# Experts: each round issues this expert's scatter first and the gather of the expert three ahead behind it

**Trace summary.** One profiled execution on the slowest core, in us unless ns is written; L12 is line 12 of the kernel. 1 busy time (PEld: TensorE's weight loads), 2 busy tenths in 40 slices (PEclk: granted clock), 3 DMA queues, 4 the chain that ended last, 5 costly groups with the idle time before them and its releaser, 6 DMA issues. The chain is left out here.

```text
span 2226.1 us, 99082 instructions
## 1 busy us (share of the span) xinstructions
PE 1958.5 (88%) x42171; PEld 1331.1 (60%) x42194; DVE 1359.7 (61%) x3275; ACT 826.6 (37%) x1694; POOL 767.5 (34%) x987
## 2 busy tenths in 40 slices
PE   6889888988859999999999999978788888888885
PEld 4544444444337777777777777756555666665663
DVE  3564556545666666666666666668655656666563
ACT  2222232223222222222222222225455656666563
POOL 1000000000022333333333333333347767677774
PEclk9799999999979999999999999989899999999998
DMA  7000000000111111211112111142379999999996
GB/s 288 1 1 0 0 0 0 0 0 17 41 27 24 23 25 21 26 22 25 23 22 26 21 25 22 23 98 86 127 184 231 236 231 242 240 244 236 231 242 119
DMA packets 95260, 191.96 MB, mean 86 GB/s; under 512 B 14424, under 2 KB 40448, under 8 KB 95216
## 3 DMA queue, kind: packets, MB, share of 16 engines
q1 hardware_dynamic: 65360, 119.27, 20.6%
q0 software_dynamic: 29184, 72.11, 16.2%
q10 hardware_dynamic: 672, 0.01, 0.0%
HBM read 127.39 MB, written 43.58 MB: 77 GB/s over the span
## 5 line engine op out<-in xcount | busy, mean ns | idle before, releaser
L860 PE MATMUL bank<-whi,hx 128*8 128x128 bf16 (+1 forms) x20480 | 486.8, 222 | 32.0 <-DVE hx L1039 13.9
L860 PEld LDWEIGHTS bank<-whi,hx 128*8 128x8 bf16 (+1 forms) x20480 | 362.5, 114 | 134.7 <-DVE hx L1039 129.8
L1741 PE MATMUL bank<-xgT,wgu_hi 128*112 128x256 bf16 (+1 forms) x1536 | 272.1, 279 | 69.2 <-DVE xgT L1860 58.9
L860 PE MATMUL bank<-wlo,hx 128*8 128x128 bf16 (+1 forms) x12288 | 309.2, 220 | 0.3 <-issue 0.3
L1700 POOL DMA_INDIRECT out_rows<-y,slot_tok x128 | 223.7, 1748 | 157.9 <-issue 115.6
L1052 POOL COPY xT<-hx 128x32 f32 x256 | 62.3, 243 | 527.3 <-DVE hx L1039 527.3
L843 PE MATMUL bank<-w_in,xc 128*128 (+1 forms) x528 | 230.1, 520 | 0.0
L1741 PEld LDWEIGHTS bank<-xgT,wgu_hi 128*112 128x112 bf16 (+1 forms) x1536 | 178.1, 122 | 85.1 <-issue 78.0
L860 PEld LDWEIGHTS bank<-wlo,hx 128*8 128x8 bf16 (+1 forms) x12288 | 214.5, 95 | 0.5 <-issue 0.5
L948 ACT ACTIVATE dr<-rT 128x32 f32<-128x32 f32 x256 | 67.8, 265 | 394.5 <-DVE rT L1024 394.5
L1741 PE MATMUL bank<-xgT,wgu_lo 128*112 128x256 bf16 (+1 forms) x768 | 213.5, 278 | 0.0
(11 more groups left out here) (274 smaller groups left out, 3707.7 us busy)
## 6 DMA issues: line engine op xcount, KB each, us to landing
wgu<-in_w_gate_up SPq DMA_DIRECT2D x64, 704.0 KB, 5.5
gseed<-parts SPq DMA_DIRECT2D x199, 96.0 KB
wdn<-in_w_down SPq DMA_DIRECT2D x64, 224.0 KB, 3.6
wdn<-in_w_down SPq DMA_DIRECT2D x64, 128.0 KB, 4.8
x<-in_x SPq DMA_DIRECT2D x4, 1024.0 KB, 14.5
hs_rows<-rows SPq DMA_DIRECT2D x16, 256.0 KB, 2.4
out_rows<-x SPq DMA_DIRECT2D x16, 256.0 KB, 2.3
w_in<-in_W_qkv SPq DMA_DIRECT2D x1, 3072.0 KB, 19.4
```

The source lines that it names most:

```text
L860: last = nc.tensor.matmul(into[32 * j:32 * j + rows, 0:P], hk, part[:, k, at:at + P], start=False, stop=(a + 1 == len(passes) and k == KC ...
L1741: last = nc.tensor.matmul(out, wgu_part[s][j][:, k, cols], xgT[:, i, k, :], start=(k == 0 and (i, j) == PARTS[0]), stop=(k == KC - 1 and ( ...
```

**Timings so far.**

| what | value |
|---|---|
| median time of 3 runs | 2232.3 us |
| the profiled execution: time, span | 2228.26 us, 2226.1 us |
| TensorE busy in the span | 1958.5 us (88%) |
| GpSimd busy in the span | 767.5 us (34%) |
| first and last gather instruction of the expert stage | 1601.0 us, 2187.9 us |
| first and last scatter instruction | 1630.1 us, 2215.8 us |
| 1900 to 2000 us: TensorE, VectorE, ScalarE, GpSimd busy | 88.56, 61.65, 62.30, 71.10 us |
| 1900 to 2000 us: granted clock, DMA busy share | 1.00, 0.99 |
| weight load of gate and up: size, issue to landing | 704 KB, 5.5 us |

**Computes.**

```
E = 64; H = 512; I = 176; K = 8; CAP = 2 * N * K // E      # CAP = 256 slots per expert
buf = zeros((E, CAP, H)).at[flat_e, p].add(x[rows] * valid[:, None])    # gather of token rows
g = einsum('ech,ehi->eci', buf, w_gate)
u = einsum('ech,ehi->eci', buf, w_up)
y = einsum('eci,eih->ech', silu(g) * u, w_down)
y_tok = y[flat_e, p] * (topk_w.reshape(-1) * valid)[:, None]
return zeros((n, H)).at[rows].add(y_tok)                   # scatter-add of token rows
```

**Change tried.** Only the order of two calls in GpSimd's loop is exchanged. Before, round e issued the gather of expert e+3 and then the scatter of expert e. Now round e issues the scatter of expert e and then the gather of expert e+3. The first three gathers ahead of the loop stay as they are.

```diff
                 for e in range(RING - 1):
                     gather(e)
                 for e in range(E):
+                    add_rows(e)
                     if e + RING - 1 < E:
                         gather(e + RING - 1)
-                    add_rows(e)
                 for s in range(2):
                     for h in range(2):
                         pool.wait_ge(added[s][h], 16 * (E // 2))
```

**Predicted.** A two-expert loop through the late gather was to bound the expert stage: 19.8 us, with slower landing 10.1 us per expert against 9.27. Over some 60 experts, 2232 + 50 - 5 = 2277 us, range 2248 to 2305.

**Outcome.** Slower: a run takes 6.6% more time than it did.

The kernel after the change took 2383.2 us (median of 4 runs, 2371.8 to 2392.2) against 2234.4 us for the kernel before beside it: ratio 1.0657, 95% interval 1.0595 to 1.0719. That is 149 us more, 2.3 us for each of the 64 experts. The instructions are the same on every engine; only GpSimd's order differs.

What follows compares the result with a forecast made beforehand.

Steps and rivals of the forecast that it cites:

- the loop that sets the pace: Expert stage, scatter to the scatter two experts on: 19.8 us, 9.9 per expert, taken as 10.1 with slower landing.
- That the gather would come too late, and a loop take over: GpSimd's second gather, issued one round later, would land some 8 us late; a two-expert loop then sets the pace.
- The slack of about 1 us: Before the change, the second gather was issued 6.7 us ahead of its transposes, for a landing of 5.8 us.
- the scatters' backlog: Scatters ran about 5 us behind their y; the gathers' delay would take this up before the loop binds.
- The landing: Second gather, from issue to data there: 5.8 us, taken as 6.3 because gathers now fall into the 704 KB weight load.
- TensorE's gate/up and down matmuls to the next y: Loop term on TensorE, from the start of gate/up to the next y: 6.43 us.
- The wake-up from y to the scatter: Loop term between y and GpSimd's scatter: 0.3 us.
- GpSimd's issue: Loop term on GpSimd, from first scatter to second gather: 5.64 us.
- the transposes with the copies: Loop term between the gather's landing and gate/up, transposes and xT copies: 1.65 us.
- The 5 us that the vanished backlog was to give back at the end: At the kernel's end, scatters no longer running behind their y would save about 5 us.
- The way to the other side: Gathers land in 3.6 us, loop 17.7 us for two experts, old pace kept: 2226 us; chance faster 0.04, within 0.3% 0.07.

**Why the prediction was wrong.**

The forecast was slower, 2277 us (2248 to 2305); measured were 2383.2 us, 149 us slower instead of 45. The direction and the loop that sets the pace held; the size of the loop did not, because a part of the mechanism was left out of it: the wait lowers TensorE's clock. The loop runs from an expert's scatter over the gather behind it, TensorE and `y` to the scatter two experts on.

**The main cause of the outcome** is that every gather starts one GpSimd round later, behind a scatter that itself waits for a result of TensorE. TensorE then waits for gathers (86.5 us in all, 14.0 before), and a loop over two experts sets the pace: 23.4 us, 11.7 us per expert, where the stage before went at 9.27. That it is the late start of the gathers is shown by a run: the changed order with eight gather buffers instead of four, so that the gather behind the scatter is seven experts ahead, took 2233.1 us, the time of the kernel before (ratio 1.0002, 0.9975 to 1.0029).

**That the gather would come too late, and a loop take over:** right. The slack of about 1 us was there, the delay took up the scatters' backlog, and the scatters then waited mostly for `y` (286.7 of 331.5 us of GpSimd's idle time before them). Not foreseen was that only every second round waits (29 of 55).

**The landing, taken as 5.8 us and raised to 6.3 for the weight load beside it:** right, 6.31 us in the loop. With half of the gate/up weight load it was 4.88 us and the kernel took 2301.0 us. The Trainium skill, "Trainium Kernel Development and Optimization", Key Constraints, says that DMAs issued from SyncE's, ScalarE's and GpSimd's queues all run on the same 16 DMA engines and interleave; the run agrees.

**TensorE's gate/up and down matmuls to the next y, taken as 6.43 us:** this is the term that failed; it measured 8.50 us. It was read where TensorE hardly stands and its clock is full. After the change 27 of 55 gate/up passes were slow, and all 27 followed a wait for a gather (29 rounds waited): in the loops with a wait they took 6.17 us instead of 4.15 on average, with matmuls at a granted clock of 1.2 instead of 2.4 GHz for part of it. In one such round TensorE stood 1.80 us for the first half of the gather and 0.28 for the second, and the clock then was 0.50 for 6.8 us. The whole term rose by 2.07 us. With TensorE kept busy by twelve added matmuls per expert in its two standing stretches, 1 pass of 55 stayed slow. So the wait makes the clock fall, the slow matmuls make `y` late, and the late `y` makes the next gather late. The Trainium skill, "TensorE: Matmul & The Clock Gate", section "HAM oscillation — how this bites in real kernels", describes this pattern, a burst of matmuls that starts at half rate again after each wait for a DMA; this trace agrees in 27 of 29 waits. I left it out of the sum.

**The wake-up from y to the scatter, taken as 0.3 us:** 0.83 us behind the end of ScalarE's instruction (1.52 from its start), 0.5 us more. GpSimd's issue, and the transposes with the copies, were each 0.2 us more.

The terms add up: 2.07 + 0.53 + 0.21 + 0.19 and 0.05 for the landing are 3.05 us, on a loop of 20.3, so 1.5 us per expert, over 62 experts 94 us. The forecast of 2277 us becomes 2371 us, 12 us below the measured median and just below the lowest run (2371.8). Some 3 us of the rest is the backlog at the end (below); the remainder is not taken apart.

**How much the low clock costs:** an estimate is 1.7 to 2.0 us of each loop, 0.85 to 1.0 us per expert, some 53 to 62 us of the 149. It is read from loops with and without a slow gate/up pass inside one trace each (with the change alone 23.48 us against 21.75, the latter in two loops only), and it takes the other terms of the loop as fixed. No run shows it: none removed the low clock and left the rest as it was. Two runs tried. Twelve added matmuls per expert held the clock (1 slow gate/up of 55) and the kernel took 2368.4 us, but GpSimd's issue and the landing grew by 2.0 us in the same loop; the old order with the same twelve took 2313.4 us. Four added ones, in the gap of the copies, left 10 slow gate/ups of 55, and the kernel took 2357.3 us, a gain not clear of the intervals. So the clock's share of the 149 us stays open.

**The 5 us that the vanished backlog was to give back at the end:** 1.6 us. The last expert's first scatter was issued 5.7 us behind the start of its `y`, against 7.3 before.

**The way to the other side, gathers that land in 3.6 us:** its terms add up to 17.6 us, not 17.7, which changes nothing. It did not happen: the gathers' median landing was 6.2 us, not 3.6.

**What to carry to other kernels.**

When a transfer is moved behind an instruction that waits for a result, look for the loop that closes through it, and sum all of it, wake-ups too; the buffers ahead decide whether that loop binds. If it makes TensorE wait, look in the trace before for matmuls behind such a wait, and price those of the loop by them: here the three gate/up passes behind a wait took 5.7 to 5.8 us, the others 4.15. Before an order is blamed, move the same transfer earlier with more buffers and the same order: one run tells order from distance.

**What the runs showed of the hardware.**

GpSimd's indirect DMA instruction takes longer when it runs beside VectorE: in the loops with a wait the first gather of a pair took 1.09 us on average after the change, and 2.37 us with twelve added matmuls, where it began inside VectorE's split of the gate/up weights (1.62 us), in one round 0.15 us behind its start, and ended 0.9 us behind VectorE's end. In that run the 59 gathers that began inside this split took 2.09 us on average, the other 69 at most 1.08 us. The cause is not shown: no run changed VectorE's work alone.

The clock came back while TensorE worked: in the round told above it was 0.50 from 1903.0 to 1909.8 us, while TensorE was busy for 5.9 of 6.8 us, and 1.00 from there on, still inside the same gate/up pass. So slow and full-speed passes alternate in most of the stage: a slow round is so long that the next expert's gather has landed by its end, TensorE doesn't wait, and the next pass is at full clock.
